# Maxima as bf16 pieces, scores that alternate between row groups, and probabilities loaded in blocks of 32 columns

**Profile.** How to read it: one execution, slowest core, us unless ns; L and a number is a source line. 1 busy time by engine, 2 the same in 40 slices (tenths; PEclk the granted TensorE clock), 3 DMA queues, 4 the chain that set the end, 5 groups by cost and what they waited for, 6 DMA issues and landing times.

```text
span 262.6 us, 8027 instructions; the slowest of 8 cores (257.4 to 262.6 us)
## 1 busy us (share of the span) xinstructions
PE 238.5 (91%) x3364; PEld 168.1 (64%) x3364; DVE 165.1 (63%) x413; ACT 128.4 (49%) x249; POOL 116.0 (44%) x142
## 2 busy tenths in 40 slices
PE   6688999999998999999999999969979989788882
PEld 4435576767765667777687767757957766566431
DVE  4315488767799658885984662668467633955534
ACT  2444365756556245657545534445546714853051
POOL 6287687656777256887455311021273001620100
PEclk9999999999999579999999999997999999999997
DMA  6999600000000000000000000000000000000000
GB/s 125 335 331 355 220 4 4 4 2 2 2 2 2 2 1 2 2 2 4 2 2 2 4 2 2 2 0 2 0 1 4 4 0 2 0 2 0 0 2 20
DMA packets 1620, 9.59 MB, mean 37 GB/s; under 512 B 176, under 2 KB 560, under 8 KB 1072
## 3 DMA queue, kind: packets, MB, share of 16 engines
q1 hardware_dynamic: 1584, 9.08, 10.9%
HBM read 8.95 MB, written 0.13 MB: 35 GB/s over the span
## 4 chain that ended last, share of the span: by engine, by line
PE 74%; DVE 10%; issue 6%; ACT 4%; DMA 3%; POOL 1%; POOLq 0%; SPq 0%; DVEq 0%; ACTq 0%
PE psO L1662 12%; PE psT L1639 10%; PE psT L1627 8%; PE psS L1610 8%; PE psK L1585 4%; PE psV L1597 3%; DMA x<-x_tiles 3%; PE psK L1586 3%; PE psS L1034 2%; PE psK L1569 2%; PE psK L330 2%; PE psS L587 2%; PE psV L1681 2%; PE psQ L1708 1%; PE psK L572 1%
## 5 line engine op out<-in xcount | busy, mean ns | idle before, releaser
L1439 DVE TENSOR_REDUCE maxes<-psS 128x16 f32<-128x1024 f32 x32 | 39.1, 1221 | 20.1 <-PE psS L1610 20.0
L1840 POOL TENSOR_TENSOR kx<-kT,w_A 128x1024 f32<-128x1024 f32 x16 | 32.1, 2004 | 29.7 <-ACT kT L1767 29.7
L1610 PE MATMUL psS<-kx,qT 32*64 32x256 f32 x512 | 40.1, 432 | 0.8 <-DVE maxes L1439 0.8
L1627 PE MATMUL psT<-maxwide,maxpick 32*64 32x512 f32 x256 | 37.3, 653 | 1.6 <-DVE maxwide L1446 1.6
L1639 PE MATMUL psT<-qx,kT 32*64 32x256 f32 x512 | 34.8, 387 | 0.0
L1846 POOL TENSOR_TENSOR qx<-qT,w_A 128x1024 f32<-128x1024 f32 x16 | 30.3, 1895 | 6.3 <-PE psT L1639 5.4
L1775 ACT ACTIVATE shifted<-psT 128x1024 f32<-128x1024 f32 x16 | 16.4, 1024 | 31.0 <-PE psT L1639 31.0
L1639 PEld LDWEIGHTS psT<-qx,kT 32*64 32x64 f32 x512 | 20.1, 138 | 13.4 <-issue 8.5
L1775 ACT ACTIVATE probs<-psT 128x1024 f32<-128x1024 f32 x16 | 16.4, 1024 | 21.9 <-PE psT L1639 21.8
L1610 PEld LDWEIGHTS psS<-kx,qT 32*64 32x64 f32 x512 | 18.6, 146 | 7.5 <-issue 4.6
L1662 PEld LDWEIGHTS psO<-vbd,probs 128*64 128x64 f32 x512 | 17.0, 143 | 5.9 <-issue 5.9
(11 more groups left out here) (319 smaller groups left out, 474.0 us busy)
## 6 DMA issues: line engine op xcount, KB each, us to landing
w_D<-weights_D SPq DMA_DIRECT2D x1, 2608.0 KB, 27.1
w_F<-weights_F SPq DMA_DIRECT2D x1, 1536.0 KB, 12.3
w_C<-weights_C SPq DMA_DIRECT2D x1, 1256.0 KB, 18.4
context<-ctx_T SPq DMA_DIRECT2D x1, 1024.0 KB, 16.2
x<-x_tiles SPq DMA_DIRECT2D x1, 896.0 KB, 7.9
w_E<-weights_E SPq DMA_DIRECT2D x1, 637.5 KB, 28.0
w_A<-weights_A SPq DMA_DIRECT2D x1, 329.0 KB, 5.9
w_B<-weights_B SPq DMA_DIRECT2D x1, 321.5 KB, 12.9
```

Of the source, the lines that this page charges most:

```text
L1439: nc.vector.tensor_reduce(maxes[:, k % 2, 2 * half:2 * half + 2, 0:2 * HG], psSS[:, :].rearrange("p (g r m) -> p g r m", g=2, m=S), AX.X, ...
L1610: last = nc.tensor.matmul(psS[g % 2][o:o + 64, (b // 2) * 256:(b // 2) * 256 + 256], qT4[rows_of(g), k % 4, batch(b)], kx2[rows_of(g), k % ...
L1627: nc.tensor.matmul(psT[g % 2][64 * e:64 * e + 64, :], maxpick[rows_of(g), e, :], maxwide[rows_of(g), m % 2, :], start=True, stop=False)
L1840: nc.gpsimd.tensor_tensor(kx2[:, k % 2, :, :], bc(kT4[:, k % 4, :], 1, HG), bc(w("headmask"), 2, TOK), ALU.mult).then_inc(t.kx.sem, 1)
```

**Old kernel.**

| | before |
| --- | --- |
| time, median of 3 runs | 266.13 us (265.52 to 266.92) |
| span of the profiled execution (slowest core) | 262.6 us |
| spans of the 8 cores | 257.4 to 262.6 us |
| PE (TensorE matmul) busy | 238.5 us, 91% |
| PEld (weight load) busy | 168.1 us, 64% |
| DVE (VectorE) busy | 165.1 us, 63% |
| ACT (ScalarE) busy | 128.4 us, 49% |
| POOL (GpSimd) busy | 116.0 us, 44% |
| chain that ended last | PE 74%, DVE 10%, issue 6%, ACT 4% |
| its lines | L1662 12%, L1639 10%, L1627 8%, L1610 8% |
| L1446, maxwide (DVE) | 16 of 688 ns |
| granted TensorE clock, slowest core | 0.968 |

**Task.**

```python
x = x + L0_attn(layernorm(x))             # 16 heads of 8, softmax over 64 keys
x = x + L0_xattn(layernorm(x), ctx)       # the same with keys and values from ctx, 4 kv heads
x = x + L0_ffn(layernorm(x))              # 8 experts, top 2, means over all 2048 tokens
x = x + L1_attn(layernorm(x))             # causal
x = x + L1_xattn(layernorm(x), ctx)       # with a learned temperature
x = x + L1_ffn(layernorm(x))              # quantised linear layers and a convolution
# an attention:
scores = einsum('bhqd,bhkd->bhqk', q, k) * scale
out = einsum('bhqk,bhkd->bhqd', softmax(scores), v)
```

**Patch.** The maxima of each row are split into three bf16 pieces: the upper 16 bits of the float32 word, then those of what is left, then again; the two subtractions run on VectorE on 128 x 32 elements each. The pieces of an item stand in the 32 slots of a group and are transposed together as bf16; a plain copy of 128 x 128 bf16 takes them to SBUF. The stationary operand now picks the three rows of one head and block with -1 and sums them, so that a half step has 16 bf16 products of 128 columns in place of 4 float32 products (8 instructions) of 512. Natural and transposed scores alternate, four products of each in turn. The products with values take 32 columns of probabilities instead of 64 as the stationary operand, so that there are twice as many and they go to four column tiles instead of two.

```diff
@@ -28,6 +28,8 @@
 VW = DH + 1
 SLOT = 32
 SLOTS = P // SLOT
+PIECES = 3
+QT = 32
 ITEMS = 2 * PAIRS
 CHOSEN_TILES = (0, TILES - 6, TILES)
 E8, FI = 8, 64
@@ -43,7 +45,7 @@
 
 PACKS = {
     "A": [("ident", P), ("headmask", HG), ("groupmask", G), ("A_wq", D), ("A_wk", D), ("A_wv", D),
-          ("A_bq", 1), ("A_bk", 1), ("A_bv", D), ("gamma", 1), ("beta", 1), ("maxpick", 2), ("maxsign", HG)],
+          ("A_bq", 1), ("A_bk", 1), ("A_bv", D), ("gamma", 1), ("beta", 1), ("maxpick", 2 * HG)],
     "B": [("B_wq", D), ("B_wk", D), ("B_wv", D), ("B_bq", 1), ("B_bk", 1), ("B_bv", 1), ("B_wo", D), ("B_bo", D)],
     "C": [("C_gate", E8), ("C_lb", E8), ("C_wg", FC * P), ("C_wu", FC * P), ("C_wd", FC * D),
           ("C_margin", E8 * E8), ("C_sel", 4 * P)],
@@ -155,8 +157,9 @@
         vcontext = sb("vcontext", [P, PB, H // 2, 2, VW])
         vbd3 = sb("vbd3", [P, 3, 2, H, 2, VW])
         maxes = sb("maxes", [P, 2, G, SLOT])
-        maxwide = sb("maxwide", [P, 2, 2 * HG * S])
-        maxpick = sb("maxpick", [P, 2, S])
+        upper = maxes[:].bitcast(BF16).rearrange("p k g (s half) -> p k g s half", half=2)[:, :, :, :, 1]
+        maxT = sb("maxT", [P, 2, P], BF16)
+        maxpick = sb("maxpick", [P, 2 * HG, S], BF16)
         tokT = sb("tokT", [P, TOK])
         gate = sb("gate", [P, E8])
         ownT = sb("ownT", [P, TOK])
@@ -256,6 +259,7 @@
         hiddenbank = [psS[0], psS[1], psT[0], psT[1], psS[0]]
         maskbank = [psK[:, 0:TOK], psK[:, TOK:2 * TOK], psT[1][:, 0:TOK], psT[1][:, TOK:2 * TOK]]
         psTb = [t[:, :].bitcast(BF16) for t in psT]
+        psMax = psQ[:, 0:P // 2].bitcast(BF16)
         O = psO[:, 0:2 * H * VW].rearrange("p (a h v) -> p a h v", a=2, h=H)
 
 
@@ -1341,7 +1345,7 @@
 
         norm_in = sems("in", "stats aggr vareps rstd shift normed xT_ps")
 
-        t = sems("pipe", "xT qk_ps qk kx qx v_ps v nat rowmax max_ps wide tsc exp pv recip heads headsT_ps headsT out_ps "
+        t = sems("pipe", "xT qk_ps qk kx qx v_ps v nat rowmax split max_ps wide tsc exp pv recip heads headsT_ps headsT out_ps "
                          "res plusbias")
         STEPS = range(-3, ITEMS + 5)
 
@@ -1439,13 +1443,23 @@
             nc.vector.tensor_reduce(maxes[:, k % 2, 2 * half:2 * half + 2, 0:2 * HG], psSS[:, :].rearrange("p (g r m) -> p g r m", g=2, m=S),
                                     AX.X, ALU.max).then_inc(t.rowmax.sem, 1)
 
-        def pipe_max_wide(dve, k):
+        def pipe_max_split(dve, k):
+
+            per = 2 * HG
+            for n in range(PIECES - 1):
+                if n == 0:
+                    wait(dve, t.rowmax, 2 * k + 2)
+                else:
+                    wait(dve, t.split, 2 * k + n)
+                whole, cut = slice(n * per, n * per + per), slice(n * per + per, n * per + 2 * per)
+                nc.vector.tensor_tensor(maxes[:, k % 2, :, cut], maxes[:, k % 2, :, whole], upper[:, k % 2, :, whole],
+                                        ALU.subtract).then_inc(t.split.sem, 1)
+
+        def pipe_max_copy(dve, k):
 
             wait(dve, t.max_ps, k + 1)
             wait(dve, t.tsc, 2 * (k - 1))
-            nc.vector.tensor_tensor(maxwide[:, k % 2, :].rearrange("p (t h q) -> p t h q", t=2, h=HG),
-                                    bc(psQ[:, 0:P].rearrange("p (t q) -> p t q", t=2), 2, HG),
-                                    bc(bc(w("maxsign"), 1, 2), 3, S), ALU.mult).then_inc(t.wide.sem, 1)
+            nc.vector.tensor_copy(maxT[:, k % 2, :], psMax[:, :]).then_inc(t.wide.sem, 1)
 
         summed = psO[:, 0:H * 2 * VW].rearrange("p (h e v) -> p e h v", e=2, v=VW)
 
@@ -1518,7 +1532,7 @@
                 dve.wait_ge(loads["C"].sem, loads["C"].at(16))
                 nc.vector.tensor_copy(selmat[:], w("C_sel", E8)).then_inc(c.selmat.sem, 1)
             if there(i - 1):
-                pipe_max_wide(dve, i - 1)
+                pipe_max_copy(dve, i - 1)
             if there(i):
                 pipe_max(dve, i, 0)
             if there(i + 3):
@@ -1539,6 +1553,7 @@
                 dve_hidden(dve, (0, 1))
             if there(i):
                 pipe_max(dve, i, 1)
+                pipe_max_split(dve, i)
             if there(i - 2):
                 pipe_heads(dve, i - 2)
                 if not second(i - 2):
@@ -1602,51 +1617,63 @@
 
             return slice(SLOT * g, SLOT * g + SLOT)
 
-        def natural_scores(pe, k, pairs):
-
-
-            for g, b in pairs:
-                o = 64 * (b % 2)
-                last = nc.tensor.matmul(psS[g % 2][o:o + 64, (b // 2) * 256:(b // 2) * 256 + 256], qT4[rows_of(g), k % 4, batch(b)],
-                                        kx2[rows_of(g), k % 2, :, batch(b)], start=True, stop=True)
+        def natural_scores(pe, k, half, n):
+
+            for b in (2 * n, 2 * n + 1):
+                for g in (2 * half, 2 * half + 1):
+                    o = 64 * (b % 2)
+                    last = nc.tensor.matmul(psS[g % 2][o:o + 64, n * 256:n * 256 + 256], qT4[rows_of(g), k % 4, batch(b)],
+                                            kx2[rows_of(g), k % 2, :, batch(b)], start=True, stop=True)
             return last
 
+        def minus_maxima(pe, k, half):
+
+            for h in range(HG):
+                for e in range(2):
+                    for g in (2 * half, 2 * half + 1):
+                        to = psT[g % 2][64 * e:64 * e + 64, :].rearrange("p (n h q) -> p n h q", n=2, h=HG)
+                        nc.tensor.matmul(to[:, :, h, :], maxpick[rows_of(g), e * HG + h, :], maxT[rows_of(g), k % 2, :],
+                                         start=(h == 0), stop=False)
+
+        def transposed_scores(pe, k, half, n):
+
+            for e in range(2):
+                for g in (2 * half, 2 * half + 1):
+                    last = nc.tensor.matmul(psT[g % 2][64 * e:64 * e + 64, n * 256:n * 256 + 256], kT4[rows_of(g), k % 4, batch(2 * e + n)],
+                                            qx2[rows_of(g), k % 2, :, batch(2 * e + n)], start=False, stop=(n == 1))
+            return last
+
         def pipe_block(pe, i, half):
 
 
             m, over = (i - 2, 1) if half == 0 else (i - 1, 0)
-            scored = (2 * over, 2 * over + 1)
             if there(m):
-                if m == 0:
-                    pe.wait_ge(init.consts.sem, init.consts.at(2))
                 wait(pe, t.wide, m + 1)
                 wait(pe, t.qx, m + 1)
                 wait(pe, t.exp, 2 * m + over)
-                for e in range(2):
-                    for g in scored:
-                        nc.tensor.matmul(psT[g % 2][64 * e:64 * e + 64, :], maxpick[rows_of(g), e, :], maxwide[rows_of(g), m % 2, :],
-                                         start=True, stop=False)
+                minus_maxima(pe, m, over)
             if there(i):
                 wait(pe, t.kx, i + 1)
                 wait(pe, t.qk, 2 * i + 2)
                 wait(pe, t.rowmax, 2 * i + half)
-                natural_scores(pe, i, [(g, b) for b in range(PB) for g in (2 * half, 2 * half + 1)]).then_inc(t.nat.sem, 1)
-            if there(m):
-                for n in range(2):
-                    for e in range(2):
-                        for g in scored:
-                            b = 2 * e + n
-                            last = nc.tensor.matmul(psT[g % 2][64 * e:64 * e + 64, n * 256:n * 256 + 256],
-                                                    kT4[rows_of(g), m % 4, batch(b)],
-                                                    qx2[rows_of(g), m % 2, :, batch(b)], start=False, stop=(n == 1))
-                last.then_inc(t.tsc.sem, 1)
+            for n in range(2):
+                if there(i):
+                    nat = natural_scores(pe, i, half, n)
+                    if n == 1:
+                        nat.then_inc(t.nat.sem, 1)
+                if there(m):
+                    tsc = transposed_scores(pe, m, over, n)
+                    if n == 1:
+                        tsc.then_inc(t.tsc.sem, 1)
 
         def pipe_max_transpose(pe, k):
 
-            wait(pe, t.rowmax, 2 * k + 2)
+            if k == 0:
+                pe.wait_ge(init.consts.sem, init.consts.at(2))
+            wait(pe, t.split, 2 * k + 2)
             wait(pe, t.wide, k)
             wait(pe, c.logits, k - 4 - PAIRS + 1)
-            nc.tensor.transpose(psQ[:, 0:P], maxes[:, k % 2, :, :].rearrange("p g s -> p (g s)"), ident).then_inc(t.max_ps.sem, 1)
+            nc.tensor.transpose(psMax[:, :], upper[:, k % 2, :, :].rearrange("p g s -> p (g s)"), identb[:]).then_inc(t.max_ps.sem, 1)
 
         def pipe_values(pe, k, half):
 
@@ -1659,9 +1686,10 @@
                 for h in range(HG):
                     for n in range(2):
                         head = HG * g + h
-                        last = nc.tensor.matmul(psO[64 * n:64 * n + 64, head * 2 * VW:(head + 1) * 2 * VW],
-                                                ring[:, g, n * 256 + h * S:n * 256 + h * S + S],
```

(8 more changed lines are left out.)

**Estimate beforehand.** TensorE was taken to set the pace at 7.83 us per item, with GpSimd and VectorE near after the change. Savings of 5 x 1.8 + 8 x 1.3, about 20 us, led to 246 us, range 236 to 258 us.

**Outcome.** New time over old: 1.0286, so slower.

The changed kernel takes 274.46 us (median of 4 runs, 271.61 to 275.06), the kernel before 265.82 us beside it. The ratio is 1.0286, with a 95% interval of 1.0237 to 1.0335: slower by 2.9%, where 246 us and a faster kernel were forecast. (Ratios leave out disturbed runs, so they can differ a little from the quotient of two medians.)

A forecast was written before the change was run, and what follows sets the result against it.

The forecast's parts named there:

- A block goes from 1.88 to about 1.2 us: Block of scores on TensorE: short maxima, natural and transposed scores together; gives back 0.65 us, 1.3 us per item.
- a half of the values products from 1.04 to 0.6 us: Values products on TensorE: half the columns on four tiles save 0.85 us per item although instructions double.
- The 31 ns for such an instruction: Maxima products on TensorE: 31 ns per instruction on one of four tiles, or twice that; sixteen take 0.15 to 0.3 us.
- The strongest way to the other side: TensorE limited by instruction count, 32 ns each: 32 halves add 0.72 us each, 289 us; slower overall given 0.09.
- The subtractions and the copy: VectorE, between maxima and transpose: they replace a copy of 0.69 us, cost nothing net, but lengthen the way.
- The other engines are near: Per item, GpSimd needs about 6 us, VectorE some 7 us in the routed second half, limiting the gain to 1.8 or 1.3 us.
- The saved 2.1 us per item: TensorE in the pipeline: blocks give back 1.3 us and values products 0.85 us per item, leaving 5.7 us of 7.83.

**Why the prediction was wrong.**

The changed kernel is 2.9% slower (274.46 against 265.82 us), although TensorE's own work in the pipeline became nearly as short as was forecast. The main cause: TensorE stopped being the engine that always has work. Between 40 and 160 us it was idle for 24.5 us of the slowest core where it had been idle for 2.4 us, and after such waits it was granted 1.2 instead of 2.4 GHz: a mean clock of 0.85 to 0.93 in that stretch instead of 0.96 or more. It waited for two things, the way of the maxima through VectorE (4.8 to 12.8 us per core, 1.6 us before) and its own instructions (3.2 to 11.9 us in the products with values).

What the runs give to each, in steps from the changed kernel down:

| kernel | us | ratio to the kernel before | step, us |
| --- | --- | --- | --- |
| changed | 274.46 | 1.0286 | |
| with 16 tiny extra products per item, which take most of the breaks in its instruction stream away | 267.96 | 1.0063 | -6.5 |
| with 16 extra products that also keep TensorE busy and its clock at 0.95 | 260.96 | 0.9839 | -7.0 |
| that, and without the two subtractions on VectorE | 254.73 | 0.9607 | -6.2 |

The order of the steps matters, since the stalls and the clock hang together: leaving out the subtractions first, with no extra products, took 13.3 us off at once. Nor is each step one cause. The first is a gain of the slowest core, 273.2 to 267.1 us, while the median core gained 0.8 us. In the second the clock rose, and at the same time VectorE's additions ahead of the maxima's copy, of which 3 or 4 in 8 had taken about 2 us in place of 0.43 us, each time with a copy on GpSimd begun just before it, were all short again; no run here separates the two. The third step is the cleanest: the way of the maxima became shorter, and all else that is seen to change with it is a product on VectorE for a later layer (3.45 to 1.75 us), behind which TensorE had waited 0.38 us.

Point by point:

- *A block goes from 1.88 to about 1.2 us, a half of the values products from 1.04 to 0.6 us.* Right: 1.21 and 0.67 us where nothing disturbs them. The number of instructions was indeed not what held the values products, since twice as many took 0.37 us less; that it was the load of columns fits, as an instruction on one tile went from 62 to 42 ns, but columns and tiles were changed together. (The 31 ns for such an instruction, used for the maxima and said to be estimated further on, is worked out nowhere and was too low.) With the values products alone changed, the kernel took 255.90 us, 3.6% less than before.
- *The strongest way to the other side is a limit by the number of instructions, 32 ns each, 289 us.* The price was wrong, 64 products took 0.67 us and not 2.08 us; the mechanism was wrong in its form, but there is one of its kind. In the changed kernel, and not in the values products alone, TensorE breaks off in the middle of the values products, at the same products on most cores, a multiple of about 252 matmul and load instructions apart, and starts again about 1.4 us after a 16 KB packet has landed on the instruction queue; over its 37 packets there are 251 such instructions for each. These breaks came to 11.3 us on a core whose longest was 1.9 us.
- *The subtractions and the copy replace an operation of 0.69 us on VectorE and cost nothing net, though they lengthen the way.* This step failed. Work was added up where latency should have been: at a kept clock their removal was worth 6.2 us. With maxima and alternation changed but the values products as before, the ratio to the kernel before was 1.0009: the shorter block of TensorE brought nothing, as TensorE then waited 5.6 to 6.9 us per core for the maxima and ran at a clock of 0.82 to 0.93.
- *The other engines are near, so 1.8 us of an early item and 1.3 us of a late one are gained.* Sums of busy time per item (some 6 us for GpSimd, 7 us for VectorE) were taken as the new pace. VectorE's order of work matters: the copy that TensorE waits for stood behind a product for a later layer that took 3.44 us on four cores, for 1.75 us on all before; on the slowest core GpSimd had begun a copy of its own 0.25 us ahead of it, and TensorE waited 3.48 us. With the large extra products that product took 3.45 us on all eight cores too, but TensorE waited only 0.38 us behind it on the slowest core: what such a delay costs depends on what other work TensorE has. The metric takes the worst of eight: the median core lost 3 us, the slowest 10.6 us.
- *The clock.* It had no term in the sum, though the prediction left TensorE idle. The saved 2.1 us per item were to become idle time, by the prediction's own reckoning that other engines set the pace, and the profile before already showed slices with a clock of 5 and 7 tenths; the first followed a single wait of 1.6 us for the maxima's copy, behind which TensorE ran at 1.2 GHz for some 10 us. With extra work that only keeps it busy the changed kernel took 260.96 us, and with equally many extra products of almost no work 267.96 us, at clocks of 0.95 and 0.90 (a part of these 7.0 us may be the short additions on VectorE). The Trainium skill (TensorE: Matmul & The Clock Gate, "HAM oscillation — how this bites in real kernels") tells of a kernel that waits between bursts and so starts each one cold; the trace agrees, with a projection of 1.22 us instead of 0.70 us after the wait of 3.48 us.

What stays open: why the breaks vanish when 16 tiny products (32 instructions with their loads) are added per item, or when the maxima or the values products are as before. Where the 16 KB limits fall and how densely the instructions stand before them both change, and no run here changed one without the other. How the 7.0 us divide between the clock and the additions on VectorE is open too. So is whether the alternation alone costs something: with it, the old maxima and the values products of 32 columns the kernel took 258.74 us, without it 255.90 us, and the intervals of the two ratios touch.

**What to carry to other kernels.**

Once the engine that sets the pace is sped up past the next one, price what its idle time does: here a saving of 33 us of TensorE's work (an estimate: 2.1 us, by the undisturbed pieces, in each of 16 items) became 24 us of waits in the pipeline and a clock that made the rest longer, while the part of the change that left TensorE 96% busy gave 9.8 us. Try the parts of a change apart, since a part that gains alone can lose on top of another (255.90 us alone; 274.46 us on top of the others, which without it left the time as it was). Before adding even small operations between a producer and the engine that waits, follow the chain and the order of work around them rather than the sum of busy times.

**What was not expected of the hardware.**

- Adding work to the engine with the longest busy time made the kernel faster: 16 extra products of 224 columns per item took it from 274.46 to 260.96 us.
- TensorE seems to run out of instructions: breaks of up to 2.0 us inside 64 products without a wait, at the same places on most cores, with 470 or so matmul and load records per item; 16 tiny products more per item took them from 10.4 to 1.1 us on one core.
- VectorE's operation of 0.43 us took 1.92 us, and one of 1.75 us took 3.44 us, when GpSimd had begun a copy of about 2 us a quarter of a microsecond earlier; when VectorE began first, its product took 1.75 us and GpSimd's copy 3.16 us.
- A single wait of TensorE of 1.6 us was followed by some 10 us at 1.2 in place of 2.4 GHz in the kernel before.
- Two small subtractions on VectorE took 0.42 us in one item and 0.83 us in another.
